# Transposing loads for expert tiles, alternating layers in the feed-forward, direct stores for its last groups, and reordered early loads

## The edit

- Experts: a tile's rows are loaded with a DMA that transposes them straight into `xT`, from where TensorE's layer 1 reads them; TensorE's transposes and ScalarE's copy go. The token numbers come by a second small DMA (8 bytes a row). The load into a buffer waits for the end of layer 1 of the tile that used it.
- Feed-forward: for each of 8 chunks TensorE runs the first layer of the next group and then the second layer of this one; before, all chunks of one layer came first. The loop is unrolled. In the pass for the largest value, the transposes of later groups are put between chunks.
- Outputs: the last four groups add x and bias to their result on VectorE and are stored by SyncE, half a group at a time; only the first four are accumulated by GpSimd.
- Start: `wst`, the first `z`, bias, state, gate weights and the first expert weights are loaded in that order, and the preparations wait for their own loads.

```diff
mixture, VectorE, last group: its maximum in two halves
+                        if is_last(g) and p == E // 2 - 1:
+                            dve.wait_ge(y_acc, YG * g + acc_index(p, q2 + 1, 1) + 1)
+                            dve.tensor_reduce(ymax[:, g + q2 // 2:g + q2 // 2 + 1],
+                                              y[:, GT * g + q2:GT * g + q2 + 2].rearrange("p q d -> p (q d)"),
+                                              AX.X, ALU.max).then_inc(ymax_in, 1)
 def experts_pe(pe):
-            transposes(0, 0, 0)
-                pe.wait_ge(xT_ready, n + 1)
+                pe.wait_ge(xT_in[p], 16 * m + 16)
                 for f in range(FC):
...
-                if not is_tile(n, SLOT_TILES - 1):
-                    transposes(n + 1, m + p, 1 - p)
 def experts_act(act):
-                act.activation(xT[:, p].rearrange("p s k n -> p (s k n)"), psh(6), ACT.Copy).then_inc(xT_ready, 1)
 def load_rows(r, p):                                      # SyncE
-                sp.dma_start(xg_rows[:, p], rows_d[bass.ds(r, 1)].rearrange("a (q p) n -> p (a q) n", p=P)).then_inc(xg_in[p], 16)
+                sp.dma_start(xg_tail[:, p], rows_d[bass.ds(r, 1), :, D - 1:D + 1].rearrange("a (q p) n -> p (a q) n", p=P))\
+                  .then_inc(xg_in[p], 16)
+                row = rows_d[bass.ds(r, 1)].rearrange("a r n -> (a r) n")
+                sp.dma_start_transpose(xT[:, p].rearrange("p s k n -> p (s k) n"), row[:, 0:D].bitcast(F16))\
+                  .then_inc(xT_in[p], 16)
...
-                    sp.wait_ge(xT_ps, n + 1)
+                    sp.wait_ge(l1_psum, FC * n + FC)
                     load_rows(ahead, p)
 def ffn_pe(pe):
             def row_max(n):
-                pe.wait_ge(yq_T, 2 * n + 2)
+                pe.wait_ge(yq_T, 2 * n + 1)
...
+                    if f in (2, 5) and 2 * n + 2 + f // 5 < GROUPS:
+                        transposes(2 * n + 2 + f // 5)
...
             def group(g, buf):
-                if not is_last(g):
-                    hidden(g + 1)
...
+                    for f in range(FC):
+                        hidden(g + 1, f)
+                        wait_rounded(pe, g, f)
+                        for q in range(GT):
+                            last = output(buf, f, q)
 def ffn_dve(dve):
+                stored_here = isinstance(g, int) and g >= ADDED          # ADDED = 4
+                th = y[:, GT * g + 2 * half:GT * g + 2 * half + 2] if stored_here else xh
...
+            def x_with_bias(g):
+                xg_ = x1[:, GT * g:GT * g + GT]
+                dve.tensor_tensor(xg_, xg_, bq2.rearrange("p (a d) -> p a d", a=1).broadcast_to([P, GT, D]), ALU.add)\
+                   .then_inc(xb_ready, 1)
...
+                    if is_tile(g, 0):
+                        dve.wait_ge(bq_ready, 3)
+                        for k in range(ADDED, GROUPS):
+                            x_with_bias(k)
 SyncE, after the loads of x1
-            for g in range(GROUPS):
+            for g in range(ADDED):
                 sp.dma_start(out[:, GT * g:GT * g + GT], x1[:, GT * g:GT * g + GT]).then_inc(x_out, 16)
+            for n in range(2 * ADDED, 2 * GROUPS):
+                sp.wait_ge(ob, n + 1)
+                sp.dma_start(out[:, 2 * n:2 * n + 2], y[:, 2 * n:2 * n + 2]).then_inc(last_out, 16)
 SyncE, at the start
             sp.dma_start(wst, WT).then_inc(w_in, 16)
+            sp.dma_start(z[:, 0], zT[:, 0]).then_inc(z_in[0], 16)
...
+            sp.dma_start(gw[:], gate_wT).then_inc(gw_in, 16)
+            for j in range(2):
+                load_w(0, j)
 TensorE, at the start
-            pe.wait_ge(prep, 8)
+            pe.wait_ge(prep, 2)
             pe.wait_ge(z_in[0], 16)
+            for part in range(3 * DC):
+                if part == 2:
+                    pe.wait_ge(prep, 5)
+                z_part(0, part)
```

More of the change, by code:

```diff
@@ L32 @@
 RING = 4
+ADDED = GROUPS // 2
 W_SCALE = 256.0
@@ L180, in build_program @@
         stage = sb("stage", [P, 2, 1024], F32)
-        lane = sb("lane", [P, 6144 + 2 * SQ], F32)
+        lane = sb("lane", [P, 6144], F32)
         part = carve(lane[:])
[L185 to L188, removed]
         xT = part(2 * 2 * DC * ST, F16).rearrange("p (b s k n) -> p b s k n", b=2, s=2, k=DC)
-        w1qT = xg_flat[:, 0:DC * F].bitcast(BF16).rearrange("p (k f) -> p k f", k=DC)
+        w1qT = part(DC * F, BF16).rearrange("p (k f) -> p k f", k=DC)
         w2qT = xT.rearrange("p b s k n -> p (b s k n)").bitcast(BF16).rearrange("p (f d) -> p f d", f=FC)
@@ L199, in build_program @@
         obuf = part(2 * SQ * D).rearrange("p (b q d) -> p b q d", b=2, q=SQ)
+        xg_tail = sb("xg_tail", [P, 2, SQ, 2], F32)
+        xg_dest = xg_tail[:, :, :, 1]
         ones = sb("ones", [P, P], F32)
@@ L238, in build_program @@
         imax = sb("imax", [P, FC, 4], F32)
-        ymax = sb("ymax", [P, GROUPS], F32)
+        ymax = sb("ymax", [P, GROUPS + 1], F32)
         pmax = sb("pmax", [P, 2], F32)
@@ L266, in build_program @@
         w_in = sem("w_in")
+        b_in = sem("b_in")
+        h_in = sem("h_in")
+        gw_split = sem("gw_split")
         small_in = sem("small_in")
@@ L295, in build_program @@
         xg_in = [sem(f"xg_in{i}") for i in range(2)]
-        xT_ps = sem("xT_ps")
-        xT_ready = sem("xT_ready")
+        xT_in = [sem(f"xT_in{i}") for i in range(2)]
         out_ready = sem("out_ready")
@@ L346, in build_program @@
         x_out = sem("x_out")
+        xb_ready = sem("xb_ready")
+        last_out = sem("last_out")
         yq_ps = sem("yq_ps")
@@ L837, in mix @@
                                    .then_inc(y_acc, 1)
-                dve.wait_ge(y_acc, YG * g + YG)
-                dve.tensor_reduce(ymax[:, bass.ds(g, 1)], y[:, bass.ds(GT * g, GT)].rearrange("p q d -> p (q d)"),
-                                  AX.X, ALU.max).then_inc(ymax_in, 1)
+                        if is_last(g) and p == E // 2 - 1:
[3 more added lines that the diff above has]
+                                              AX.X, ALU.max).then_inc(ymax_in, 1)
+                if not is_last(g):
+                    dve.wait_ge(y_acc, YG * g + YG)
+                    dve.tensor_reduce(ymax[:, bass.ds(g, 1)], y[:, bass.ds(GT * g, GT)].rearrange("p q d -> p (q d)"),
+                                      AX.X, ALU.max).then_inc(ymax_in, 1)
             mix_groups(dve, mix)
         def ffn_groups(eng, group):
[L847 to L852, removed]
+            for g in range(GROUPS):
                 group(g, g % 2)
@@ L881, in row_max @@
                     for m in range(2):
+                        if f == 0 and m == 1:
+                            pe.wait_ge(yq_T, 2 * n + 2)
                         for k in range(DC):
@@ L894, in ffn_pe @@
             largest(0)
-            for n, groups in enumerate((range(0, 3), range(3, 6), range(6, 8), ())):
-                for g in groups:
-                    transposes(g)
+            for g in range(2):
+                transposes(g)
+            for n in range(GROUPS // 2):
                 row_max(n)
@@ L904, in ffn_pe, with hidden @@
             pe.wait_ge(ia_mx, FC * GROUPS // 2)
[L906 to L913, removed]
+            def hidden(g, f):
+                if not (is_tile(g, 0) and f < 4):
+                    pe.wait_ge(hb_h, FC * g + f - 3)
+                for k in range(DC):
+                    last = pe.matmul(ps[:, f % 4], w1qT[:, k, f * P:(f + 1) * P], yqT[:, k, bass.ds(GN * g, GN)],
+                                     start=(k == 0), stop=(k == DC - 1))
+                last.then_inc(hb_ps, 1)
@@ L915, in group, with output @@
+            def output(buf, f, q):
+                return pe.matmul(ps[:, 4 + 2 * buf + q // 2, (q % 2) * D:(q % 2 + 1) * D],
+                                 hq[buf][:, f, q * P:(q + 1) * P], w2qT[:, f], start=(f == 0 and q % 2 == 0),
+                                 stop=(f == FC - 1), skip_group_check=True)
             def group(g, buf):
-                if not is_last(g):
-                    hidden(g + 1)
                 if not is_tile(g, 0) and not is_tile(g, 1):
                     pe.wait_ge(ob_s, 2 * (g - 1))
-                for q in range(GT):
-                    for f in range(FC):
[L922 to L927, removed]
@@ L929, in ffn_pe @@
-            hidden(0)
+                if is_last(g):
+                    for half in range(2):
+                        for f in range(FC):
+                            if half == 0:
+                                wait_rounded(pe, g, f)
+                            for q in (2 * half, 2 * half + 1):
+                                last = output(buf, f, q)
+                        last.then_inc(ob_ps, 1)
+                else:
+                    for f in range(FC):
+                        hidden(g + 1, f)
+                        wait_rounded(pe, g, f)
+                        for q in range(GT):
+                            last = output(buf, f, q)
+                            if f == FC - 1 and q % 2:
```

(100 more changed lines are left out.)

## The program it belongs to

```python
# L0: cond = gated scan over 256 steps, 16 sequences, width 256
gate = sigmoid(h @ Wh.T + z_t @ Wz.T + b);  h = tanh(h * (1 - alpha) + gate * z_t)
# L0: ffn = 8 experts, 256 -> 1024 -> 256, two per token, summed without weights
idx  = top_k(softmax(xt @ gate_w + gate_b), 2);  mask = one_hot(idx).sum(1) > 0
out  = einsum('eth,te->th', relu(xt @ w1[e] + b1[e]) @ w2[e] + b2[e], mask)
x = x + out
# L1: cond = mixture of a shared gated unit and 8 routed experts, top 2
y = (shared(x) + routed(x)) / 3
# L1: ffn on y, quantised: activations to uint8 by the largest value of the whole tensor,
# weights to int8 per row, biases to int32 multiples
h = relu(quant_linear(y, w1, b1))          # 256 -> 1024
x = x + quant_linear(h, w2, b2)            # 1024 -> 256
```

## Where the time went without the edit

| quantity | value |
|---|---|
| median of 3 runs | 1263.15 us (1262.4 to 1264.03) |
| profiled execution, its own time | 1267.8 us |
| its span in the trace | 1264.8 us |
| busy: TensorE matmul, VectorE, ScalarE, GpSimd | 1123.6, 892.9, 583.3, 250.9 us |
| mean granted clock of TensorE | 0.987 of full speed |
| expert stage, first to last TensorE work | 381.9 to 813.5 us |
| pass for the largest hidden value, VectorE's reductions | 1147.9 to 1188.7 us, 32 of 1.18 us |
| feed-forward loop and output | 1189.8 us to the end |
| direct store of a group to the output, issue to landing | 4.9 us (512 KB) |

### One profiled run, no edit

One profiled execution on the slowest core, in us unless ns is written; L12 is line 12 of the kernel. 1 busy time (PEld: TensorE's weight loads), 2 busy tenths in 40 slices (PEclk: granted clock), 3 DMA queues, 4 the chain that ended last, 5 costly groups with the idle time before them and its releaser, 6 DMA issues.

```text
span 1264.8 us, 32645 instructions
## 1 busy us (share of the span) xinstructions
PE 1123.6 (89%) x10732; PEld 864.7 (68%) x10733; DVE 892.9 (71%) x3002; ACT 583.3 (46%) x1782; POOL 250.9 (20%) x289
## 2 busy tenths in 40 slices
PE   6777777787768999999999999889999999987895
PEld 4665666565557999998899999746766666763263
DVE  5677677676775587965555555468898889987875
ACT  3555555555553444444444444362445533434373
POOL 1002112112114675343333333300000000001001
PEclk9999999999999999999999999989999999998998
DMA  6222333233233475343333333243000000000035
GB/s 174 76 72 89 90 97 97 82 93 109 71 91 106 102 166 133 91 70 59 58 53 60 62 62 62 36 132 134 2 1 1 0 1 0 1 1 1 1 51 83
DMA packets 57527, 84.36 MB, mean 67 GB/s; under 512 B 7361, under 2 KB 47170, under 8 KB 57410
## 3 DMA queue, kind: packets, MB, share of 16 engines
q1 hardware_dynamic: 41186, 57.94, 16.1%
q0 software_dynamic: 16224, 24.96, 10.9%
HBM read 51.36 MB, written 35.70 MB: 69 GB/s over the span
## 4 chain that ended last, share of the span: by engine, by line
PE 75%; ACT 9%; DVE 9%; issue 3%; DMA 1%; SPq 1%; POOL 0%; DVEq 0%; ACTq 0%; POOLq 0%
PE ps L570 23%; PE ps L1105 16%; PE ps L1117 16%; PE ps L1660 7%; DVE ps L1589 5%; PE ps L1665 4%; ACT work L1516 4%; ACT ps L1511 3%; DVE imax L986 2%; PE ps L924 2%; PE ps L1630 1%; PE ps L1086 1%; ACT W L955 1%; PE ps L1638 1%; PE ps L911 1%
## 5 line engine op out<-in xcount | busy, mean ns | idle before, releaser
L1141 ACT ACTIVATE lane<-ps,b_now 128x256 f32<-128x256 f32 x312 | 147.4, 474 | 240.1 <-PE ps L1105 216.4
L1105 PE MATMUL ps<-lane,W 128*128 128x256 f16 x1872 | 213.3, 274 | 2.2 <-ACT lane L1129 1.3
L1117 PE MATMUL ps<-W,lane 128*128 x1872 | 210.7, 273 | 0.0
L1105 PEld LDWEIGHTS ps<-lane,W 128*128 x1872 | 184.0, 98 | 25.1 <-issue 2.8
L1117 PEld LDWEIGHTS ps<-W,lane 128*128 128x128 f16 x1872 | 181.5, 98 | 20.4
L1660 PE MATMUL ps<-work 128*128 128x16 f16 x2048 | 99.1, 177 | 89.5 <-ACT work L1516 88.8
L1660 PEld LDWEIGHTS ps<-work 128*128 128x128 f16 x2048 | 76.3, 107 | 141.3 <-ACT work L1516 139.9
L1284 POOL DMA_INDIRECT results<-lane,dest x78 | 123.8, 1588 | 231.3 <-DVE lane L1198 195.8
L570 PE MATMUL ps<-W,work 128*128 128x512 f16 x768 | 168.7, 382 | 0.0
L1210 DVE TENSOR_TENSOR lane<-lane 128x256 f16<-128x256 f32 x312 | 133.4, 427 | 10.8
L570 PEld LDWEIGHTS ps<-W,work 128*128 128x128 f16 x768 | 74.9, 98 | 90.1 <-issue 2.2
(11 more groups left out here) (214 smaller groups left out, 1533.7 us busy)
## 6 DMA issues: line engine op xcount, KB each, us to landing
lane<-rows SPq DMA_DIRECT2D x39, 257.0 KB
stage<-in_w1T SPq DMA_DIRECT2D x16, 512.0 KB, 3.7
stage<-in_w2T SPq DMA_DIRECT2D x16, 512.0 KB, 4.0
b_now<-in_b SPq DMA_DIRECT2D x39, 128.0 KB
work<-in_zT SPq DMA_DIRECT2D x32, 128.0 KB, 2.2
results<-in_xn SPq DMA_DIRECT2D x32, 128.0 KB
W<-results SPq DMA_DIRECT2D x8, 512.0 KB, 3.8
out<-W SPq DMA_DIRECT2D x8, 512.0 KB, 4.9
```

What stands on the lines that cost most here:

```text
L1105: last = pe.matmul(ps[:, f % 4, 0:ST], of_e(W1[:, bass.ds(e, 1), a, k, f * P:(f + 1) * P]), xT[:, p, b, k], start=(i == 0 and k == 0), sto ...
L1117: last = pe.matmul(ps[:, 4 + q, 0:D], hid[:, a, f, q * P:(q + 1) * P], of_e(W2[:, bass.ds(e, 1), b, f]), start=(i == 0 and f == 0), stop=( ...
L1141: act.activation(v4[:, f % 4], ps[:, f % 4, 0:ST], ACT.Relu, bias=b1_now[:, p, f:f + 1], scale=A_SCALE / W_SCALE).then_inc(l1_v, 1)
```

## Expected

TensorE was taken to bound the stretches changed, except VectorE in the pass for the largest hidden value. The terms' gains summed to 30.7 us, giving a forecast of 1233 us, between 1225 and 1250 us.

## On the chip

New time over old: 0.9756, so faster.

| quantity | before | after |
|---|---|---|
| median | 1263.52 us (1262.4 to 1264.03, 4 runs) | 1232.53 us (1230.95 to 1234.25, 4 runs) |
| ratio, with 95% interval | 1 | 0.9756 [0.9739, 0.9773] |
| span of the profiled execution | 1264.8 us | 1229.8 us |
| start of TensorE's first expert matmul to start of VectorE's last expert output | 384.0 to 813.5 us | 377.6 to 790.0 us |
| VectorE's 32 reductions for the largest hidden value, first to end | 40.8 us | 38.7 us |

The kernel is 31.0 us faster. The two spans differ by 35.0 us, 4 us more than the medians, so the difference of two traces shows where the time went but not each microsecond of it. The fourteen other executions of the kernel before, timed beside the experiments, had spans of 1260.1 to 1263.7 us.

A forecast was written before the change was run, and what follows sets the result against it.

The forecast's parts named there:

- the end of the kernel: Last stores: SyncE's direct half-group store needs no 0.86 us descriptor writing and no read of the old output; 4 us gained.
- the pass for the largest value: Pass finding the largest hidden value, 40.8 us with 37.8 us of reductions: transposes spread within it give about 2.5 us.
- the feed-forward loop: Feed-forward groups: alternating chunks save 0.5 us each over seven, VectorE's work takes part back; 2 us gained by VectorE's end.
- the split maximum: Pass for the largest hidden value: splitting its last maximum gains 0.6 us.
- the expert tiles' transposes on TensorE: Expert loop: the transposing DMA removes a 0.45 us gap 38 times, 17.1 us, and 2.0 us at the first tile.
- the strongest way to the other side: Expert loop: transposing DMA lands late, 20 us a tile, 64 us more, about 1314 us; chance of slower overall 0.13.
- The start: Kernel start, where step 0 waits until 10.01 us: loads in order of use gain 2.5 us.

## Review

### Why the time fell by 31 us, and where the prediction's terms were off

The predicted 1233 us met the measured 1232.53 us with a main term that was right. That the sum came out so close is partly luck: by the traces the end of the kernel and the pass for the largest value gave 6.6 us more than forecast, and the feed-forward loop and the split maximum 4.1 us less.

- **The main cause, the expert tiles' transposes on TensorE (predicted 17.1 us for 38 gaps and 2.0 us for the first tile): right.** Putting the plain loads and the transposes back into the changed kernel brought the time to 1250.99 us, 18.5 us more. The 0.45 us between a tile's two layers were filled by nothing but the transposes, and the transposing DMA has 15.7 us from the end of layer 1 to the layer 1 that needs it and lands in 3.0 to 5.2 us. So the strongest way to the other side, a landing at 20 us, was far off.
- **The end of the kernel (predicted 4 us): the term was undersized; in the traces it is 9.0 us.** From VectorE's last output to the end there were 11.4 us before and are 2.4 us now. The estimate of 4 us was for the last store alone, its descriptor writing and its read of the old output, and that fits: from issue to landing GpSimd's 512 KB took 5.7 us and SyncE's 256 KB take 2.0. What it left out is that the span before went on for 5.7 us after its last bytes had moved, 4.97 us of them a closing DRAIN instruction of GpSimd, which began once that engine's last store had landed. With GpSimd's stores put back into the changed kernel the idle 5.7 us and the DRAIN of 4.97 us came again at the end. In the changed kernel GpSimd is done with its stores earlier, and its DRAIN of 4.65 us runs from 1214.4 us beside the last groups. What the DRAIN does in that time no row shows. The Trainium skill says in "DMA: Bandwidth & Descriptors", section "SWDGE vs HWDGE vs iDMA", that an accumulating DMA can be issued by GpSimd alone; the adds on VectorE are what frees the last stores from that engine.
- **The feed-forward loop (predicted 2 us by VectorE's end): wrong in sign; the loop became 1.3 us longer, 63.36 in place of 62.05 us.** The step that failed is that the new adds would take back only part of what alternating the layers gives. Four adds in a row hold VectorE 4.62 us. So it scales the first group's output out of PSUM late, and TensorE, which now waits for that PSUM before the next group's first layer and no longer behind it, stands idle for 2.73 us and then runs at the lower granted clock (1.2 GHz) for some 3 us. With the adds left out the loop took 59.06 us, and with the same adds one at a time 59.05 us and the kernel 1229.21 us, 3.3 us less than the change as it was made. With the old order of the layers and the four adds in a row the kernel took 1230.70 us: alternating, with some 0.6 us for the unrolled loop, gains 3.0 us in the loop where nothing holds VectorE (62.05 against 59.06 us), and loses 1.7 where the adds do (61.67 against 63.36).
- **The start (predicted 2.5 us): right.** Step 0 of the scan begins 2.16 us earlier, and the old start in the changed kernel cost 2.6 us.
- **The pass for the largest value (predicted 2.5 us): undersized.** In the trace it is 4.1 us: the 32 reductions take 38.7 in place of 40.8 us, and from ScalarE's first work with the scale to the first of them it is 6.06 in place of 8.06 us. The second gain goes, by the code, to two groups' transposes being enough to begin. This has no run of its own.
- **The split last maximum (predicted 0.6 us): wrong, 0.2 us lost.** VectorE runs without a break at that place, so the first half's maximum, 0.69 us, only moved ahead of its last four accumulations, and two of 0.69 us are longer than one of 1.22 us. This is read from the traces and has no run either.

Direct stores and the new order hang together: putting all of GpSimd's stores back, with the adds going too, cost 5.3 us, and from there the old order would by the traces cost another 3.0 us, while the old order alone gains. With 18.5 us for the loads, 2.6 for the start and 4.1 for the pass the sum is 33.5 us against 31.0 measured. The 3.0 and the 4.1 us are read from traces and have no run, so which term is too large stays open.

### What to carry to other kernels

Work of TensorE that only moves data can go to a DMA when the chain of waits shows a gap with nothing else in it and the landing time is known to fit: here 3.4 us against 15.7. Work that is moved to an engine off the critical path must be laid where that engine has slack, piece by piece; four adds of 1.2 us in a row cost 4.3 us in the loop, one at a time nothing. Before an order is changed, look which waits move with it: the wait for free PSUM came ahead of work that had hidden it. Look at the end of the trace for time in which nothing runs, and at the closing instructions too: which engine issues the last store decided 9 us here, 5 of them a DRAIN that had nothing beside it.

### What the hardware showed that was not expected

- After the last bytes of GpSimd's accumulating stores the execution goes on for 5.7 us, in the kernel before and with the stores put back, and 4.97 us of them are GpSimd's closing DRAIN. With SyncE's plain stores last, the span ends 0.4 us after the landing (issue at 1227.4, landing 2.0 us later, end 1229.8): SyncE's own DRAIN takes 7 ns, and GpSimd's, 4.65 us, was over by 1219.1 us.
- A granted clock of 1.00 over the scan does not mean that the scan ran at 2.4 GHz. With the old start the profiled execution's mean clock was 0.839, and a window of its scan reads 0.50:

```profile
20.00:340.00 320.00, 247.29 (x3315) 195.55 (x3315) 226.43 (x1234) 175.29 (x976) 43.34 (x49) 0.50 0.29 89
```

  The changed kernel did 3322 matmuls in the same 320 us, at a clock that the window gives as 1.00. But its scan is no faster where the clock would show. Four transposes of 128 half-precision columns, from the chains of waits of the changed kernel and of the old start, and then eight of the same size in the expert stage, with the plain loads put back, where the clock is 1.00 too:

```profile
102.86 0.43 PE ps L1664 x4
```

```profile
105.36 0.43 PE ps L1660 x4
```

```profile
758.93 0.45 PE ps L1124 x8
```

  In the expert stage one of them takes 0.056 us, in either scan 0.107, which for 128 columns is 1.2 GHz. So both scans ran at the lower level; the changed kernel's trace holds no clock record before 381.7 us, and the 1.00 stands for that gap. This is also why the mean clock says nothing about the time here: the old start's executions with 0.839 took 1235.33 and 1235.25 us, those with 0.99 and 0.989 took 1235.02 and 1234.40. Where the lower level is recorded beside fast matmuls, it shows: in the feed-forward, two matmuls of 512 columns took 1.03 us at it and 0.59 at the higher one.
